# Second pair's Q filled in the prologue, the low part of Q subtracted by POOL, and neighbouring moves in an attention and expert kernel

## The edit

- The fill of Q of the second pair moves from step (0, 0) to the prologue, and the fill of the second pair's later K half from step (0, 1) to (0, 0).
- The low part of Q in pairs 1 to 7 is subtracted by POOL, two operations on 128 rows (the half of the rows that isn't wanted is overwritten by the shift, which now waits for it), in place of two of DVE on 64 rows. POOL also subtracts the low part of the first pair's later K half.
- The input is loaded in four transfers of two tiles in place of two of four tiles, and the statistics are taken in that order.
- In the prologue the first maxima alternate with half quanta, the shift stands ahead of the last half quantum, and the first expert operands are copied straight from PSUM, ahead of the low part of K.
- The quantum of step (0, 3) is left out there and the quanta behind it move one place on, up to step (6, 3), which had none.
- The transposes of the expert hidden rows ("turn") stand ahead of the step's values, and their copies in the same step on DVE.

```diff
--- before.py
+++ after.py
@@ -64,13 +64,13 @@
 
 
 
-FIRST_FILLS = [("k", 0, 0), ("q", 0, 0), ("k", 0, 1), ("v", 0, 0), ("v", 0, 6), ("v", 0, 2), ("v", 0, 4), ("k", 1, 0)]
+FIRST_FILLS = [("k", 0, 0), ("q", 0, 0), ("k", 0, 1), ("v", 0, 0), ("v", 0, 6), ("v", 0, 2), ("v", 0, 4), ("k", 1, 0), ("q", 1, 0)]
 
 
 def fills_of(P, g):
 
     if P == 0 and g < 3:
-        return [[("q", 1, 0)], [("k", 1, 1)], []][g]
+        return [[("k", 1, 1)], [], []][g]
     if g in (1, 2):
         f = ("v", (P + 1) // 2, ((2, 4), (0, 6))[P % 2][g - 1])
         return [f] if f[1] < PAIRS // 2 else []
@@ -80,7 +80,7 @@
 
 def fills_before(s):
 
-    return fills_of(*STEPS[s - 1]) if s else FIRST_FILLS[-1:]
+    return fills_of(*STEPS[s - 1]) if s else FIRST_FILLS[-2:]
 
 
 FILLS = FIRST_FILLS + [f for s in STEPS for f in fills_of(*s)]
@@ -108,7 +108,7 @@
     QUANTA += [(2, _G - 1, 0), (2, _G - 1, 1)] if _G else []
 QUANTUM = {q: n for n, q in enumerate(QUANTA)}
 FIRST_QUANTA = QUANTA[:3]
-LATER_STEPS = [s for s in range(len(STEPS) - SETS) if s % SETS != 3 or s == 3]
+LATER_STEPS = [s for s in range(len(STEPS) - SETS) if s % SETS != 3 or s == len(STEPS) - SETS - 2]
 STEP_OF = dict(zip(QUANTA[len(FIRST_QUANTA):], LATER_STEPS))
 QUANTUM_AT = {STEPS[s]: q for q, s in STEP_OF.items()}
 TURN_AT = {}
@@ -149,7 +149,7 @@
     if (P, g) == (0, 1):
         items = [None, None] + items
     elif g == SETS - 1:
-        items = items[:1] + [None] + items[1:]
+        items = items[:1] + [None] * (1 if fills_of(P, g) else 2) + items[1:]
     items += [None] * (4 - len(items))
     return [[x] if x else [] for x in items]
 
@@ -249,7 +249,7 @@
         pF = ps("pF", [P128, BANK])
         pX = ps("pX", [P128, BANK])
 
-        x_loaded = [sem(f"x_loaded{c}") for c in range(2)]
+        x_loaded = [sem(f"x_loaded{c}") for c in range(4)]
         table_loaded = sem("table_loaded")
         const_loaded = sem("const_loaded")
         gate_loaded = sem("gate_loaded")
@@ -283,6 +283,7 @@
         ones_made = sem("ones_made")
         k_low = sem("k_low")
         q_low = sem("q_low")
+        half_low = sem("half_low")
         shared_done = sem("shared_done")
         shared_read = sem("shared_read")
         nm_done = sem("nm_done")
@@ -351,11 +352,11 @@
 
             return slice(h * DH, (h + 1) * DH)
 
-        def rest_op(dve, f, h):
+        def rest_op(engine, f, h):
 
             first, rest, to = (Q1, Q2, h) if f[0] == "q" else (K1, K1, 1 - h)
             at = (f[1] % 2, h, span(f))
-            return dve.tensor_tensor(rest[(head(to),) + at], rot_of(ROPE[f])[head(h), :], first[(head(h),) + at].bitcast(F32), ALU.subtract)
+            return engine.tensor_tensor(rest[(head(to),) + at], rot_of(ROPE[f])[head(h), :], first[(head(h),) + at].bitcast(F32), ALU.subtract)
 
         def own(a):
 
@@ -388,7 +389,7 @@
 
         def fill_bank(f):
 
-            return (pF[:, :], pO[:, :], pX[:, :], pA[:, 0, :], pB[:, 0, :], pA[:, 0, :], pB[:, 0, :], pF[:, :])[FILL[f]] if f in FIRST_FILLS else pF[:, :]
+            return (pF[:, :], pO[:, :], pX[:, :], pA[:, 0, :], pB[:, 0, :], pA[:, 0, :], pB[:, 0, :], pF[:, :], pB[:, 0, :])[FILL[f]] if f in FIRST_FILLS else pF[:, :]
 
         def shared_bank(x):
 
@@ -414,7 +415,8 @@
 
         @block.sync
         def _(sp):
-            sp.dma_start(xn[:, 0:4, :], xp[:, 0:4, :]).then_inc(x_loaded[0], 16)
+            for c in (0, 1):
+                sp.dma_start(xn[:, 2 * c:2 * c + 2, :], xp[:, 2 * c:2 * c + 2, :]).then_inc(x_loaded[c], 16)
             sp.dma_start(qk_raw[:, :, :], wqk_in[0]).then_inc(qk_loaded, 16)
             sp.dma_start(gate_raw, gate).then_inc(gate_loaded, 16)
             sp.dma_start(gb[:, :], gate_b).then_inc(gate_loaded, 16)
@@ -500,16 +502,30 @@
             pool.tensor_tensor(Q2[:, 0, 0, :], rot_of(1), Q1[:, 0, 0, :].bitcast(F32), ALU.subtract)
             pool.tensor_tensor(Q2[:, 0, 1, :], rot_of(1), Q1[:, 0, 1, :].bitcast(F32), ALU.subtract).then_inc(q_low, 1)
 
+            pool.wait_ge(hi_done, ROPE["k", 0, 1] + 1)
+            pool.wait_ge(k_low, 1)
+            pool.wait_ge(q_low, 1)
+            rest_op(pool, ("k", 0, 1), 0).then_inc(half_low, 1)
+            pool.wait_ge(half_low, 1)
+            rest_op(pool, ("k", 0, 1), 1).then_inc(k_low, 1)
+            pool.wait_ge(k_low, 2)
             pool.wait_ge(merged_read, 1)
             pool.memset(hm[:, :, :, :, :], 0.0).then_inc(hm_cleared, 1)
             rope(("k", 1, 0))
-            for P, g in STEPS:
+            rope(("q", 1, 0))
+            for s, (P, g) in enumerate(STEPS):
                 accumulate(P, g)
                 if P and g == SETS - 1:
                     normalise(P - 1)
                 for f in fills_of(P, g):
                     if f in ROPE:
                         rope(f)
+                for f in fills_before(s):
+                    if f[0] == "q":
+                        pool.wait_ge(again_done, ROPE[f] + 1)
+                        for h in range(2):
+                            op = pool.tensor_tensor(Q2[:, f[1] % 2, h, :], rot_of(ROPE[f]), Q1[:, f[1] % 2, h, :].bitcast(F32), ALU.subtract)
+                        op.then_inc(q_low, 1)
                 if (P, g) == (0, 1):
                     pool.wait_ge(w_half, 1)
                     pool.tensor_tensor(own_gates[:, :].rearrange("p (t r) -> p t r", t=NT), halves(Lr)[:, :, 0, :],
@@ -606,7 +622,8 @@
                 q = slice(c * BANK, (c + 1) * BANK)
                 act.activation(Ls[:, q], logit_bank(c), ACT.Identity, bias=gb[:, :], scale=half[:, 0:1]).then_inc(logit_scaled, 1)
 
-            act.dma_start(xn[:, 4:8, :], xp[:, 4:8, :]).then_inc(x_loaded[1], 16)
+            for c in (2, 3):
+                act.dma_start(xn[:, 2 * c:2 * c + 2, :], xp[:, 2 * c:2 * c + 2, :]).then_inc(x_loaded[c], 16)
             load_weights(("v", 0))
             act.wait_ge(one_made, 1)
             act.activation(table_use[:, :], one[:, 0:1], ACT.Sqrt)
@@ -796,6 +813,7 @@
                                           ALU.min).then_inc(nm_done, 1)
                 elif x[0] == "shift":
                     pair = x[1]
+                    dve.wait_ge(q_low, pair + 1)
                     if pair >= 2:
                         dve.wait_ge(s_done, SETS * (pair - 1))
                     for h in range(2):
@@ -816,14 +834,15 @@
                 dve.tensor_copy(rows[:, :, diagonal(GE * G, GE)],
                                 pF[:, 0:2 * P128].rearrange("p (a m) -> p a m", m=E)[:, :, GE * G:GE * (G + 1)]).then_inc(hm_done, 1)
 
-            def experts_operand(l):
+            def experts_operand(l, merged_rows=None):
 
                 if l >= 2:
                     dve.wait_ge(slot_used, 2 * QUANTUM[1, (l - 2) // 2, (l - 2) % 2] + 2)
                 rows = mq[:, l % 2, :, :, :].rearrange("p c u m -> p c (u m)")
                 if l >= 2:
                     dve.memset(rows[:, :, diagonal(2 * (l - 2), 2)], 0.0)
-                dve.tensor_copy(rows[:, :, diagonal(2 * l, 2)], mT[:, :, 2 * l:2 * l + 2]).then_inc(mq_done, 1)
+                source = mT[:, :, :] if merged_rows is None else merged_rows
+                dve.tensor_copy(rows[:, :, diagonal(2 * l, 2)], source[:, :, 2 * l:2 * l + 2]).then_inc(mq_done, 1)
 
             def experts_hidden(G):
 
@@ -868,6 +887,9 @@
 
                 dve.wait_ge(ex_done, 1)
                 dve.reciprocal(rtotal[:, :], total[:, :]).then_inc(route, 1)
+
+            def half_gates():
+
                 dve.wait_ge(route, 5)
                 dve.tensor_tensor(half_gate[:, :], half[:, :], rtotal[:, :].to_broadcast([P128, 2]), ALU.mult).then_inc(route, 1)
 
@@ -877,8 +899,8 @@
                 dve.wait_ge(route, 4)
                 dve.tensor_tensor(W, Lx, Ls, ALU.mult).then_inc(w_ready, 1)
 
-            for t in range(NT):
-                dve.wait_ge(x_loaded[t // 4], 16)
+            for t in (0, 1, 4, 5, 2, 3, 6, 7):
+                dve.wait_ge(x_loaded[t // 2], 16)
                 st = dve.bn_stats(stats[:, t, :], xn[:, t, :])
             st.then_inc(stat_done, 1)
             moments()
@@ -906,34 +928,35 @@
             dve.wait_ge(mg_done, 1)
             dve.wait_ge(route, 5)
             dve.tensor_scalar(mg, pM[:, 0:C], rtotal[:, :], None, ALU.mult).then_inc(mg_kept, 1)
+            dve.wait_ge(merged, 1)
+            dve.wait_ge(const_made, 3)
+            experts_operand(0, pM[:, 0:KT * E].rearrange("p (k e) -> p k e", k=KT))
+            experts_operand(1, pM[:, 0:KT * E].rearrange("p (k e) -> p k e", k=KT))
+            dve.tensor_copy(mT[:, :, :].rearrange("p k e -> p (k e)"), pM[:, 0:KT * E]).then_inc(merged_read, 1)
             low(("k", 0, 0))
-            dve.wait_ge(merged, 1)
-            dve.tensor_copy(mT[:, :, :].rearrange("p k e -> p (k e)"), pM[:, 0:KT * E]).then_inc(merged_read, 1)
+            half_gates()
+            dve.wait_ge(mask_made, 2)
+            for x in FIRST_SHARED[:6]:
+                shared(x)
             dve.wait_ge(merged_read, 1)
-            dve.wait_ge(const_made, 3)
```

(50 more changed lines are left out.)

## The computation

```
x: 4 x 1024 x 256; 16 heads of 64; 32 experts, hidden 1024, top 8 tokens of each expert
xn  = layernorm(x)
q, k, v = xn @ Wq, xn @ Wk, xn @ Wv; q, k = rope(q), rope(k)
attn = softmax(causal(q @ k.T / 8)) @ v                      -> @ Wo + bo
probs = softmax over tokens (xn @ gate_w.T + gate_b); each expert takes its top 8 tokens
merged[e] = sum_k probs[k, e] * xn[token(k, e)]
o[e] = gelu([merged, 1] @ w1[e]) then [., 1] @ w2[e]         # one row for each expert
ffn  = scatter-add of o[e] * probs[k, e] to the chosen tokens
out  = x + attn + ffn
```

## Baseline

| what | before |
|---|---|
| time, median of 3 runs | 322.74 us (322.65 to 324.44) |
| profiled execution, its own time | 323.38 us |
| its span (slowest core; all cores 316.7 to 321.6) | 321.6 us |
| PE busy (matmuls) | 284.9 us, 89% |
| DVE busy | 227.5 us, 71% |
| ACT busy | 167.6 us, 52% |
| POOL busy | 163.9 us, 51% |
| chain that ended last | DVE 42%, PE 40%, issue 7%, ACT 6%, DMA 2%, POOL 1% |

### Profiler output for the unedited kernel

How to read it: one execution, slowest core, us unless ns; L and a number is a source line. 1 busy time by engine, 2 the same in 40 slices (tenths; PEclk the granted TensorE clock), 3 DMA queues, 4 the chain that set the end, 5 groups by cost and what they waited for, 6 DMA issues and landing times.

```text
span 321.6 us, 6405 instructions; the slowest of 8 cores (316.7 to 321.6 us)
## 1 busy us (share of the span) xinstructions
PE 284.9 (89%) x2356; PEld 190.8 (59%) x2356; DVE 227.5 (71%) x478; ACT 167.6 (52%) x234; POOL 163.9 (51%) x134
## 2 busy tenths in 40 slices
PE   8889778775979998999899989998999898879995
PEld 8768434442645764576457645764576455636883
DVE  0889785773677757975797579757975797664755
ACT  4558951627146554666466545664565476415220
POOL 3025803663463449534953495349534953481670
PEclk9999796996999999999999999999999999979999
DMA  6628899994999994999899949994999489700001
GB/s 167 224 67 277 282 284 297 335 322 123 279 293 315 316 300 158 300 314 343 271 339 310 307 126 309 296 331 146 325 295 284 137 316 298 238 3 0 2 0 65
DMA packets 13422, 75.52 MB, mean 235 GB/s; under 512 B 1744, under 2 KB 2896, under 8 KB 5072
## 3 DMA queue, kind: packets, MB, share of 16 engines
q1 hardware_dynamic: 11232, 70.00, 68.1%
q10 hardware_dynamic: 2160, 5.11, 5.3%
HBM read 74.58 MB, written 0.52 MB: 234 GB/s over the span
## 4 chain that ended last, share of the span: by engine, by line
DVE 42%; PE 40%; issue 7%; ACT 6%; DMA 2%; POOL 1%; ACTq 0%; DVEq 0%
PE pX L1155 9%; DVE K L358 9%; PE pF L1057 6%; PE pM L1107 5%; DVE Q L358 5%; PE pF L1045 5%; PE pO L1170 4%; DVE rcp L865 4%; DVE pM L786 4%; DVE rot L763 3%; DVE swap L762 3%; DVE parts L789 3%; PE pA L1082 3%; PE pB L1082 2%; DMA xn<-in_xp 2%
## 5 line engine op out<-in xcount | busy, mean ns | idle before, releaser
L471 POOL TENSOR_TENSOR acc<-acc,PT 128x896 f32<-128x896 f32 (+6 forms) x56 | 77.4, 1381 | 93.1 <-ACT PT L561 91.2
L786 DVE CUSTOM_DVE_ANT_0 pM<-pM,mask 128x256 f32<-128x256 f32 (+1 forms) x60 | 33.7, 561 | 34.7 <-PE pM L1107 34.5
L449 POOL TENSOR_TENSOR swap<-swap,sin 128x512 f32<-128x512 f32 x23 | 29.5, 1281 | 40.3 <-DVE swap L762 40.3
L1107 PE MATMUL pM<-K,Q 128*128 128x256 f32 (+1 forms) x105 | 35.8, 389 | 15.2 <-DVE K L358 4.5
L1057 PE MATMUL pF<-xT,wqk 128*128 128x512 f32 x132 | 35.5, 404 | 4.0 <-DVE hm L816 4.0
L561 ACT ACTIVATE PT<-pA 128x1024 f32<-128x1024 f32 (+1 forms) x16 | 14.7, 919 | 44.6 <-PE pA L1087 39.7
L561 ACT ACTIVATE PT<-pB 128x1024 f32<-128x1024 f32 (+1 forms) x16 | 14.7, 919 | 40.9 <-PE pB L1087 40.9
L1107 PEld LDWEIGHTS pM<-K,Q 128*128 128x128 f32 x105 | 17.9, 193 | 29.2 <-issue 14.8
L1155 PE MATMUL pX<-ring,hm 128*32 128x256 f32 x512 | 34.3, 413 | 0.7 <-DVE gh L833 0.6
L452 POOL TENSOR_TENSOR rot<-rot,swap 128x512 f32<-128x512 f32 x23 | 33.8, 1470 | 1.8
L1155 PE MATMUL pX<-ring,mq 128*32 128x256 f32 x512 | 34.2, 412 | 0.2 <-DVE mq L826 0.2
(11 more groups left out here) (184 smaller groups left out, 493.6 us busy)
## 6 DMA issues: line engine op xcount, KB each, us to landing
ring<-in_w SPq DMA_DIRECT2D x64, 1024.0 KB, 8.3
qk_raw<-in_wqk ACTq DMA_DIRECT2D x7, 256.0 KB, 7.4
v_raw<-in_wv ACTq DMA_DIRECT2D x4, 256.0 KB, 7.2
xn<-in_wo ACTq DMA_DIRECT2D x1, 1024.0 KB, 12.3
xn<-in_xp SPq DMA_DIRECT2D x1, 512.0 KB, 7.2
xn<-in_xp ACTq DMA_DIRECT2D x1, 512.0 KB, 7.3
cos<-in_rot_cos SPq DMA_DIRECT2D x1, 512.0 KB, 7.9
sin<-in_rot_sin SPq DMA_DIRECT2D x1, 512.0 KB, 9.7
```

The costliest lines, as they stand in the source:

```text
L449: pool.tensor_tensor(turned, turned, table(sin, f), ALU.mult).then_inc(sin_done, 1)
L471: pool.tensor_tensor(a, a, exps_of(P, g)[:, :, at:at + tile_width(j)], ALU.add).then_inc(acc_done, 1)
L786: op = dve.tensor_tensor_reduce(scores, scores, mask[:, BANK - w:BANK], -1.0, -USED, ALU.add, ALU.min, dst)
L1107: mm = pe.matmul(bank[:, at:at + w], Q1[:, pair % 2, h, i * P128:(i + 1) * P128], K1[:, pair % 2, h, k0:k0 + w], start=True, stop=True)
```

## Forecast, written ahead of the run

TensorE was taken to bound the middle pairs (busy 30.32 of 32.25 us). Gains of 4 (middle pairs) + 7 + 2.5 (first pair) + 1 (prologue), some 14.5 us, less 3 for the weight stream, gave 11.5 us: 311.2 us, range 305.5 to 317.5.

## Measured

Run time went down by 1.0%.

The changed kernel takes 320.1 us (median of 14 runs, 318.52 to 329.48) where the kernel before took 323.99 us in the same sessions: a ratio of 0.990 with a 95% interval of 0.987 to 0.992, so some 3.4 us, or 1.04%, won. In some executions of either kernel the cores of one die show a lower granted clock and the time is some per cent longer; ratios leave these out, so they are not the quotient of the medians. The forecast was 311.2 us (305.5 to 317.5).

A forecast was written before the change was run, and what follows sets the result against it.

The forecast's parts named there:

- about 7 us for the waits for Q and K of the second pair and for the clock behind them: First pair: 1.8 of a 2.27 us wait, 3.5 of a 4.48 us wait and 1.5 us for the clock won.
- 1.6 us for the fill: First pair: the fill leaves it, about 1.6 us, and goes into a prologue stretch where TensorE waits.
- 1.8 us for the quantum that left the pair: First pair: one quantum leaves for step (6, 3), worth 1.8 us, half of the 3.64 us; half charged again there.
- the 0.7 us for each of six pairs, 4 us: Middle pairs: the turn's new place mainly gives back a 0.70 us wait of the fill, 4 us over six pairs.
- charged 0.9 us: Step (6, 3): takes the quantum moved from the first pair, charged at half of its 1.8 us.
- 1 us was forecast: Prologue: smaller input transfers and maxima alternating with half quanta may give 1 us, K's later first low part offsetting some.
- its deduction for the weight stream: 3 us taken off: the stream runs at a 0.97 share of the DMA engines; a denser first pair may wait.
- DVE's 3.12 us for Q's low part: Middle pairs: DVE loses 3.12 us of work a pair, but little of that is a wait of TensorE.
- the 0.70 us behind the turn: Middle pairs: a fill waits 0.70 us for the copy behind the turn; the turn's new place can give it back.
- POOL's added work: Middle pairs: POOL's subtraction, estimated 2.6 to 3.3 us, should just fit the 3.01 us idle ahead of the accumulation.
- the forecast's worst case: Seven pairs: POOL's work does not fit, 21 us lost against 14.5 won, 329 us; slower by over 1%: chance 0.03.

## Looking back

### Why the forecast of an 11.5 us gain came out as 3.4 us

**The main cause.** The first pair gained 2.4 us (42.7 to 40.3 us, mean of the eight cores) where the forecast had some 10 us: about 7 us for the waits for Q and K of the second pair and for the clock behind them, 1.6 us for the fill and 1.8 us for the quantum that left the pair. This is the step that failed, and its three terms came out so. In steps (0, 1) and (0, 2), where the waits stood, 5.4 us were won (23.1 to 17.7 us). In step (0, 0), which the fill left, 3.2 us were lost (6.1 to 9.3 us). In steps (0, 3) and (0, 4), which the quantum left, 0.2 us were won (13.5 to 13.3 us). The second step that failed is the 0.7 us for each of six pairs, 4 us: pairs 2 to 5 won 2.3 us, but pair 1 lost 1.3 us and pair 6, which was charged 0.9 us, lost 1.7 us. The prologue gave 2.6 us where 1 us was forecast.

**What each part is worth.** With the two fills alone put back the kernel took 328.95 us, a ratio of 1.014 to the kernel before, where the changed kernel has 0.990. So the fills' new places are worth 2.5%, 8 us of the slowest core, and all other parts together cost 4.6 us where the forecast had about 6 us of gain from them before its deduction for the weight stream. That the 8 us are near the 7 + 1.6 us forecast for the fills is in part luck: the mean core gains 6.3 us by them (321.5 to 315.2 us), and the rest is that the slowest core lies 5.6 us behind the mean with the fills back and 2.7 us in the changed kernel.

**The waits were real, but not all that the engine behind them had to do.** Steps (0, 1) and (0, 2) take 15.4 to 19.3 us, by core, where they took 22.7 to 23.8 us. On the best cores this is the 7 us forecast. On the slowest a wait of 3.22 us for DVE stayed, since K's low part, 3.10 us for two operations beside POOL's accumulation, stands ahead of the reading of the maxima.

**Step (0, 0) gave back 3 us: what a whole quantum had hidden came to light.** Before, a quantum of 3.64 us stood between the shift and the first scores, and DVE rotated K of the second pair under it. The timeline of the kernel before (core 5):

```profile
49.86 3.64 PE L1155 MATMUL pX<-ring,mq 128*32 128x256 f32 x32
...
51.98 0.67 DVE L763 TENSOR_TENSOR rot<-pF,cos 128x512 f32<-128x512 f32 x1
...
53.43 1.41 PE L1082 MATMUL pA<-Q,K 128*128 128x512 f32 x4
...
59.43 1.42 PE L1082 MATMUL pB<-Q,K 128*128 128x448 f32 x8
```

After, half a quantum of 1.07 us stands there, and DVE rotates both K and Q of the second pair behind the shift. The changed kernel (core 7):

```profile
47.63 0.72 DVE L779 STREAM_SHUFFLE swap<-pF 128x512 f32<-128x512 f32 x1
48.14 1.20 PE L1111 MATMUL pA<-Q,K 128*128 128x512 f32 x4
...
48.85 0.73 DVE L779 STREAM_SHUFFLE swap<-pB 128x512 f32<-128x512 f32 x1
...
49.49 0.67 DVE L780 TENSOR_TENSOR rot<-pB,cos 128x512 f32<-128x512 f32 x1
...
50.26 1.62 PE L1084 MATMUL pF<-xT,wqk 128*128 128x512 f32 x6 [0.85 <-issue]
...
55.21 1.86 PE L1184 MATMUL pX<-ring,mq 128*32 128x256 f32 x16 [2.33 <-DMA ring<-in_w]
...
58.87 0.51 PE L1157 MATMUL pF<-ident,gh 128*128 128x128 f32 x2
59.13 1.42 PE L1111 MATMUL pB<-Q,K 128*128 128x448 f32 x8
```

The scores start, and the fill behind them must wait until DVE has read both banks, 0.85 us. The larger wait, 2.33 us, is for weights. But with half of the weights loaded that wait is gone and the step takes 9.2 to 9.4 us all the same, for another wait takes its place (core 0 of that run):

```profile
51.24 1.63 PE L1085 MATMUL pF<-xT,wqk 128*128 128x512 f32 x6 [1.16 <-issue]
...
53.39 2.37 DVE L359 TENSOR_TENSOR K<-rot,K 64x512 fp32r<-64x512 f32 x2 [1.23 <-ACT K L588]
...
56.76 0.69 DVE L781 TENSOR_TENSOR rot<-pF,cos 128x512 f32<-128x512 f32 x1
...
57.59 0.48 PE L1158 MATMUL pF<-ident,gh 128*128 128x128 f32 x2 [1.85 <-DVE rot L781]
```

The turn writes the bank of the fill, so it waits until DVE has rotated that fill. In step (0, 0) the change put K's low part ahead of this rotation on DVE (before, it stood behind), and K's low part waits for ACT. On five of the eight cores the turn waits 1.85 to 2.03 us so; on the three whose TensorE was at the lower clock in this step it waits 0.44 to 0.47 us. No run put this order back alone. With the old order of the prologue the first scores came 1.8 us later on the mean core and pair 0 was 1.9 us shorter, and the kernel's time did not move (ratio 0.986 beside 0.990, intervals overlapping). So an earlier first score was mostly no gain.

**The weight stream cost 3.4 us, about what was taken off for it, but not where it was looked for.** With half of the weights loaded the changed kernel has a ratio of 0.979 to the kernel before, in place of 0.990; the kernel before, treated so, does not move (0.999). The forecast had taken off 3 us because a denser first pair might wait for weights. That was right in size, and the stream was the reason: with the quanta close together and only four buffers, TensorE waited for weights up to 2.7 us at a time. But in the first pair it cost nothing (40.3 us with all weights, 40.4 us with half); it cost 1.3 us ahead of the first scores and 0.7 us each in pairs 1 and 6. The windows view at such waits (core 7), and where the stream of core 6 was fastest:

```profile
45.00:56.00 11.00, 6.38 (x63) 3.43 (x59) 8.81 (x20) 6.14 (x9) 5.80 (x5) 0.97 1.00 304
```
```profile
240.00:248.00 8.00, 7.59 (x69) 4.72 (x68) 4.75 (x12) 3.84 (x5) 3.31 (x4) 1.00 0.96 380
```

At the waits the DMA engines were busy throughout, at 304 GB/s. The Trainium skill, page "DMA: Bandwidth & Descriptors", section "Specifications", puts the limit of HBM for one core at about 358 GB/s. The 304 GB/s lie below it, but the 380 GB/s of the second row lie above, so the trace does not bear it out as a limit of one core over 8 us.

**Moving the quanta shifted the loss to two other places.** With the quantum put back in (0, 3) alone, pair 6 takes 30.9 in place of 34.0 us, pair 0 only 0.4 us more, pairs 2 to 5 again 129.0 us, and the time stays (ratio 0.987). The forecast had 1.8 us won in pair 0 and half of that paid in pair 6; measured were 0.4 us won and 3.1 us paid. The 2.1 us in the middle pairs, which it did not see, make up for most of it. Pair 0 gains so little by the quantum's leaving because the next scores, at the end of step (0, 4), wait for the shift of pair 1 in any case: 1.58 us before (core 6), 3.18 us after. In the changed kernel DVE comes to that shift late, since ahead of it K's low part waits 2.67 us for the high part from ACT:

```profile
87.87 1.39 DVE L359 TENSOR_TENSOR K<-rot,K 64x512 fp32r<-64x512 f32 x2 [2.67 <-ACT K L587]
```

**Pair 1 lost 1.3 us with the clock.** Behind that wait of 3.18 us the granted clock fell on seven of the eight cores. Rows of the slowest core, timeline and windows:

```profile
92.19 2.05 PE L1111 MATMUL pB<-Q,K 128*128 128x512 f32 x4 [3.18 <-DVE Q L821]
...
94.18 2.91 PE L1084 MATMUL pF<-xT,wqk 128*128 128x512 f32 x6
```
```profile
86.00:92.20 6.20, 3.02 (x40) 1.34 (x39) 4.24 (x9) 3.11 (x5) 3.91 (x4) 0.93 0.50 178
92.20:99.40 7.20, 7.20 (x44) 4.15 (x44) 1.72 (x4) 4.17 (x6) 1.76 (x3) 0.59 0.33 140
```

TensorE was busy for 3.02 of 6.20 us, and then ran at a mean of 0.59 of the full clock, mostly on the lower level of 1.2 GHz; the same fill took 1.62 us at 2.4 GHz. On the one core that kept the full clock here pair 1 took 31.7 us, on the others 33.2 to 34.4 us. That core had the same wait of 3.18 us, so the wait alone does not settle whether the clock falls. Before, all cores had 1.00 in this stretch and 32.2 us. The Trainium skill, page "TensorE: Matmul & The Clock Gate", Part 1, says that the clock is halved when the engine has been idle and restored when it is busy; the rows agree in what came before the fall on seven cores, and core 7 shows the same wait without one. Since the slowest core sets the time, such falls on some cores can cost more than the mean core shows: in the profiled executions the mean core gained 4.4 us (320.2 to 315.8 us), the slowest 1.7 us.

**The middle pairs: right size, wrong account.** The forecast was 0.7 us a pair, measured 0.55 us (32.25 to 31.7 us). It had said that DVE's 3.12 us for Q's low part were hardly waited for. That is true of the old order: moving this work alone to POOL in the kernel before gave 324.26 us, no gain (ratio 1.002). It is false of the new one: there DVE's subtraction makes a middle pair 32.7 us long, POOL's 31.7 us, and the changed kernel without POOL's subtraction takes 323.83 us, as much as the kernel before (ratio 1.0005). The new order of quanta and turn alone is a loss of 0.5 us a pair. And the 0.70 us behind the turn, on which the forecast built, was not a gain by itself: with the quanta alone put back, the turn in its new place and POOL subtracting, a middle pair takes 32.2 us, as TensorE then waits 1.27 us in the turn. So the size came out by luck, from POOL's subtraction and the new places of the quanta, which are worth something only together; whether the turn's new place is needed too, no run shows.

**POOL's added work fitted in the middle pairs, as forecast.** Two subtractions take 2.99 us and end 0.15 us before the accumulation begins. In pair 0 they did not quite: on the slowest core the accumulation of step (0, 1) began 0.8 us after its input was ready, right behind the subtraction. But the forecast's worst case, 3 us lost in each of seven pairs by way of the accumulation and 329 us in all, did not come.

What stays open: why the slowest core is further from the mean in some variants (by 5.6 us with the fills put back) than in the kernel before (1.7 to 2.1 us). The falls of the clock and the ring waits differ by core, but no run took the clock alone away, so what they cost is not shown. The four input transfers and the expert operands copied straight from PSUM were not put back by themselves, so their share of the 2.6 us won ahead of pair 0 is open too.

### What to carry to other kernels

Before counting a wait as won, ask what the engine that was waited for does in that time, and what hides it: here starting the scores earlier laid bare rotations and waits that a quantum had covered. A piece of work taken out of a stretch that ends in a wait for another engine gives nothing there. Two changes can be worth nothing or less each and 1 us a pair together, so a part that frees an engine should be tested in the order in which it is meant to work. Moving streamed work closer together needs a look at how deep its ring is, and on several cores the clock of each must be looked at, since the slowest of eight sets the time.

### What the runs showed of the hardware

Two subtractions of K's low part on DVE took 1.39 us when POOL did not run beside them (at 87.87 us on core 6) and 3.10 us beside POOL's accumulation in step (0, 1) of the same core. As against the kernel before, the mean of this operation rose from 1053 to 1199 ns, 4.4 us over its 30 instances. So of the 20.9 us of Q's subtractions that left DVE, only part came off its busy time, which fell by 13.2 us. The Trainium skill, page "SBUF — State Buffer", section "SBUF: two separate sides", says that DVE, in an instruction with two inputs in SBUF, and GpSimd hold a shared pair of ports by turns for whole instructions; the durations agree with it.
